# Value tiles spread over the gate groups, two gate slots, four weight-chunk slots

### What does this kernel compute?

```python
SHIFTS = (-32, -16, -4, -1, 1, 4, 16, 32)
xn = layernorm(x)                                   # first norm
v = einsum('bld,ed->ble', xn, value_W)              # 1024 x 1024
stacked = stack([v] + [roll(v, -s, axis=1) for s in SHIFTS], axis=2)
gates = sigmoid(einsum('bld,ed->ble', xn, gate_W))  # 9 x 1024 outputs
out = sum(stacked * gates.reshape(B, L, 9, D), axis=2)
x = x + layernorm(layernorm(out) * gamma + beta)
# second layer: quantized activations and ternary weights
xn = layernorm(x)
h = bit_linear(xn, w1); h = silu(depthwise_conv1d(h) + conv_b)
x = x + layernorm(bit_linear(h, w2))
# weight_quant: scale = 1 / mean(|w|); clip(round(w * scale), -1, 1) / scale
```

### What was edited?

The value product becomes a tenth unit of weights in front of the nine gates of each group. The first unit has ten tiles (halo and tiles 0 to 8), the next two have eight each and the last has seven. Norms of the later tiles are made during the group before and kept in DRAM untransposed; they are transposed as they come back. Value steps share the sequence of gate steps, and use the three sigmoid slots for their output. There are two gate slots instead of three, and four slots for chunks of w1 and w2 instead of two. Chunks for the mean come every second step from step 24 (before: every step from step 81).

```diff
-V_ORDER = list(range(8, NT)) + list(range(8)) + [HALO]
+V_ORDER = [HALO] + list(range(NT))
+NSTART = 10
+V_POS = [list(range(NSTART))] + [[8 * g + 2 + i for i in range(8) if 8 * g + 2 + i < NV] for g in range(1, 4)]
+NU = 10 * len(GROUPS)
 for _g, _tiles in enumerate(GROUPS):
+    USTART.append(len(STEPS))
+    for _k in V_POS[_g]:
+        V_STEP[_k] = len(STEPS)
+        STEPS.append(("v", _k))
     for _j in range(NJ):
...
+LN_AT = {}
+for _g in range(1, 4):
+    for _i, _k in enumerate(V_POS[_g]):
+        LN_AT[USTART[10 * (_g - 1)] + (12 if _g == 1 else 6) + 8 * _i] = _k
-T_ABS = 81
-T_TOT = T_ABS + NW + 3
+NWF = 4
+T_ABS = 24
+T_TOT = T_ABS + 2 * NW + 3
...
-    gate_t, gate_off = alloc("gate_t", [128, 3, DC, D], BF16)
+    wf, wf_off = alloc("wf", [128, NWF, D], F32)
+    gate_t, gate_off = alloc("gate_t", [128, 2, DC, D], BF16)
-    wf, wf_off = alloc("wf", [128, 2, D], F32)
+    xv, xv_off = alloc("xv", [128, D], F32)
+    x1b, _ = alloc("x1b", [128, D], BF16)
...
 @block.sync
+                for u in range(10, NU):
+                    if tick == USTART[u - 1] + 1:
+                        E.wait_ge(s_mm, USTART[u - 1])
+                        if u < 12:
+                            E.wait_ge(s_gst[u % 2], 16 * 5)
+                        E.wait_ge(s_gst[(u % 10) % 2], 16 * ((u % 10) // 2 + 1))
+                        E.dma_start(out=gate_t[:, u % 2], in_=vw_d if u % 10 == 0 else gw_d[u % 10 - 1]).then_inc(s_gld[u % 2], 16)
...
+                            E.dma_start_transpose(out=x1T[:, x1_slot(k)], in_=x1_d[V_ORDER[k]]).then_inc(s_x1t[x1_slot(k)], 16)
...
+                c, odd = divmod(tick - (T_ABS - 7), 2)
                 if 0 <= c < NW and not odd:
+                    if c >= NWF:
+                        E.wait_ge(s_wab, c - NWF + 1)
+                    E.dma_start(out=wf[:, c % NWF, :], in_=w_chunk(c)).then_inc(s_wld[c % NWF], 16)
+                c, odd = divmod(tick - (T_QUANT - 5), 2)
+                if 0 <= c < NW and not odd:
+                    if c >= NWF:
+                        E.wait_ge(s_wq8, c - NWF + 1)
...
 @block.gpsimd
+                for u in range(2, 10):
+                    if tick == max(USTART[u - 1] + 1, 5):
+                        E.wait_ge(s_mm, USTART[u - 1])
+                        E.wait_ge(s_gst[u % 2], 16 * (u // 2))
+                        E.dma_start(out=gate_t[:, u % 2], in_=gate_d[u - 1]).then_inc(s_gsw[u % 2], 16)
...
 @block.scalar
+                    if s >= 3:
+                        if STEPS[s - 3][0] == "v":
+                            E.wait_ge(s_vst[s % 3], vst_done(STEPS[s - 3][1])[s % 3][1])
+                        else:
+                            E.wait_ge(s_prod, STEPS[s - 3][6] + 1)
+                    if STEPS[s][0] == "v":
+                        E.activation(gr[:, s % 3, :], ps[:, u:u + 2, :], AF.Copy).then_inc(s_ev, 1)
...
-                    E.activation(wjunk[:], wf[:, c % 2, :], AF.Abs, accum_out=wpart[:, c:c + 1]).then_inc(s_wab, 1)
+                    E.activation(wf[:, c % NWF, :], wf[:, c % NWF, :], AF.Abs, accum_out=wpart[:, c:c + 1]).then_inc(s_wab, 1)
```

More of the change, by code:

```diff
@@ L51 @@
 ADDS = []
-for _s in STEPS:
-    ADDS.append((ADDS[-1] if ADDS else 0) + (1 if _s[1] else 0))
+for _s in G_NUM:
+    ADDS.append((ADDS[-1] if ADDS else 0) + (1 if STEPS[_s][2] else 0))
 NACC = 17
 SPACE = 7
-LAST = [max(n for n, s in enumerate(STEPS) if s[4] == q) for q in range(NQ)]
-CSTART = [GSTART[NJ * s[0] + NJ - 1] + 2 + SPACE * s[2] for s in (STEPS[n] for n in LAST)]
+LAST = [max(n for n in range(NG) if STEPS[G_NUM[n]][5] == q) for q in range(NQ)]
+CSTART = [G_STEP[STEPS[G_NUM[n]][1], NJ - 1, 0] + 2 + SPACE * STEPS[G_NUM[n]][3] for n in LAST]
 CHAIN_AT = {c: q for q, c in enumerate(CSTART)}
+LN_AT = {}
+for _g in range(1, 4):
+    for _i, _k in enumerate(V_POS[_g]):
+        LN_AT[USTART[10 * (_g - 1)] + (12 if _g == 1 else 6) + 8 * _i] = _k
 NW = 64
-T_ABS = 81
-T_TOT = T_ABS + NW + 3
+NWF = 4
+T_ABS = 24
+T_TOT = T_ABS + 2 * NW + 3
 T_QUANT = T_TOT + 6
-F0 = NG
+F0 = NS
 PER = [384] * 10 + [256]
@@ L234, in x1_slot, with x1t_done, gate_stationary @@
     def x1_slot(k):
-        return (k + 3) % 9
-    def stationary(t, i, kc):
-        return x1T[:, 8, kc, 63:65] if t == HALO else x1T[:, i, kc, :]
+        return 8 if k == 0 else (k - 1) % 9
+    def x1t_done(k):
+        return 16 * len([r for r in range(k + 1) if x1_slot(r) == x1_slot(k)])
+    def gate_stationary(t, kc):
+        return hx[:, kc, :] if t == HALO else x1T[:, t % 9, kc, :]
     def w_chunk(c):
@@ L244, in m_chunk, with wld_done, vst_done, v_needed @@
         return m1_d[:, c, :] if c < HC else m2_d[:, c - HC, :]
-    def vst_done(slot):
-        return 16 * (len([k for k in range(NV) if k % 6 == slot]) + (1 if (NV - 1) % 6 == slot else 0))
+    def wld_done(c, second):
+        return 16 * (c // NWF + 1 + (NW // NWF if second else 0))
+    def vst_done(k):
+        n = [0, 0, 0]
+        for r in range(k + 1):
+            n[V_STEP[r] % 3] += 32 if r == 0 else 16
+        return list(enumerate(n))
+    def v_needed(t, j):
+        if t == HALO:
+            return 1 if SHIFTS[j] > 0 else 0
+        if SHIFTS[j] == 0:
+            return t + 1
+        return t + 1 if SHIFTS[j] < 0 or t == NT - 1 else t + 2
     def x2st_done(q):
         return 16 * len([r for r in range(q + 1) if r % NACC == q % NACC and CHAIN_TILE[r] != HALO])
-    PAIR_V = NV
     with nc.Block() as block:
@@ L268, in _ @@
                 load_x(k)
[L269 to L272, removed]
+            for k in range(NSTART):
                 load_x(k + 4)
                 E.wait_ge(s_x1b, k + 1)
[L275 to L278, removed]
@@ L280, in load_v @@
-            def load_v(n):
-                if n < NG:
+                if k == 9:
+                    E.wait_ge(s_mm, 1)
+                    E.wait_ge(s_hx, 1)
+                E.dma_start_transpose(out=x1T[:, x1_slot(k)], in_=pr[:, k % 3, :]).then_inc(s_x1t[x1_slot(k)], 16)
+            for o, i in ((identf[:], identf_d), (identb[:], identb_d), (onesf[:], onesf_d), (convw[:], convw_d),
+                         (convb[:], convb_d), (mask[:], mask_d)):
+                E.dma_start(out=o, in_=i).then_inc(s_const, 16)
@@ L282, in load_v @@
+            stored = [-1]
+            def load_v(s):
+                if s < NS and STEPS[s][0] == "g":
+                    _, _, j, _, t, _, n = STEPS[s]
                     if n >= 6:
                         E.wait_ge(s_prod, n - 5)
-                    _, j, _, t, _ = STEPS[n]
-                    E.dma_start(out=vr[0:tile_p(t), n % 6, :], in_=token_rows(v_d, t, SHIFTS[j])).then_inc(s_vld[n % 6], 16)
[L287 to L290, removed]
@@ L291, in _ @@
-            for tick in range(F0 + FT + TAIL):
-                load_v(tick + 5)
[L294 to L311, removed]
+                    k = v_needed(t, j)
@@ new lines, in load_v @@
+                    if k > stored[0]:
+                        for slot, value in vst_done(k):
+                            E.wait_ge(s_vst[slot], value)
+                        stored[0] = k
+                    E.dma_start(out=vr[0:tile_p(t), n % 6, :], in_=token_rows(v_d, t, SHIFTS[j])).then_inc(s_vld[n % 6], 16)
+            for tick in range(5, F0 + FT + TAIL):
+                load_v(tick + 5)
+                for u in range(10, NU):
[5 more added lines that the diff above has]
+                        E.dma_start(out=gate_t[:, u % 2], in_=vw_d if u % 10 == 0 else gw_d[u % 10 - 1]).then_inc(s_gld[u % 2], 16)
+                k = LN_AT.get(tick + 3)
+                if k is not None:
+                    if k > NSTART:
+                        E.wait_ge(s_x1b, k)
+                    E.dma_start(out=xv[:], in_=token_rows(x_d, V_ORDER[k], 0)).then_inc(s_xv, 16)
+                for g in range(1, 4):
+                    for i, k in enumerate(V_POS[g]):
+                        if tick == G_STEP[g - 1, NJ - 1, i] + 2:
+                            E.wait_ge(s_mm, G_STEP[g - 1, NJ - 1, i] + 1)
+                            E.wait_ge(s_x1s, 16 * (k - NSTART + 1))
+                            E.dma_start_transpose(out=x1T[:, x1_slot(k)], in_=x1_d[V_ORDER[k]]).then_inc(s_x1t[x1_slot(k)], 16)
+                if tick == 30:
+                    E.dma_start(out=gamma[:], in_=gamma_d).then_inc(s_gmb, 16)
+                    E.dma_start(out=beta[:], in_=beta_d).then_inc(s_gmb, 16)
@@ L402, in _ @@
             E.wait_ge(s_ini, 1)
[L403 to L412, removed]
-                    if tick == GSTART[j - 2] + 1:
-                        load_gate(j)
+            E.dma_start(out=gate_t[:, 1], in_=gate_d[0]).then_inc(s_gsw[1], 16)
+            for k in range(NSTART):
+                deviation(k)
+            for tick in range(5, F0 + FT + TAIL):
+                for u in range(2, 10):
[3 more added lines that the diff above has]
+                        E.dma_start(out=gate_t[:, u % 2], in_=gate_d[u - 1]).then_inc(s_gsw[u % 2], 16)
+                if tick == 20:
```

(154 more changed lines are left out.)

148 lines of the change are left out of this document (58 added, 90 removed).

### Where does the old version spend its time?

One profiled execution on the slowest core, in us unless ns is written; L12 is line 12 of the kernel. 1 busy time (PEld: TensorE's weight loads), 2 busy tenths in 40 slices (PEclk: granted clock), 3 DMA queues, 4 the chain that ended last, 5 costly groups with the idle time before them and its releaser, 6 DMA issues.

```text
span 2418.3 us, 34545 instructions; the slowest of 8 cores (2405.0 to 2418.3 us)
## 1 busy us (share of the span) xinstructions
PE 2128.5 (88%) x10242; PEld 1002.8 (41%) x10242; DVE 1725.5 (71%) x2523; ACT 1002.6 (41%) x1360; POOL 409.1 (17%) x789
## 2 busy tenths in 40 slices
PE   0989999998887998898988866599999999999998
PEld 0334444443333433343433322255555555555553
DVE  1542555667775888876887788977987887887773
ACT  0223223255654444444444354444444444444430
POOL 1110000013232223302233123101101010000111
PEclk9999999999998999998999978899999999999999
DMA  9997877798886766777667712011111112101112
GB/s 189 297 275 183 214 202 200 250 295 300 273 292 223 264 235 217 255 265 252 245 224 251 227 63 70 31 49 49 49 36 49 51 34 67 49 27 53 36 53 70
DMA packets 186742, 390.90 MB, mean 162 GB/s; under 512 B 82840, under 2 KB 91288, under 8 KB 180412
## 3 DMA queue, kind: packets, MB, share of 16 engines
q1 hardware_dynamic: 152092, 283.53, 37.9%
q10 hardware_dynamic: 32592, 84.20, 9.2%
q0 software_dynamic: 1872, 20.97, 5.4%
HBM read 308.03 MB, written 84.18 MB: 162 GB/s over the span
## 4 chain that ended last, share of the span: by engine, by line
PE 36%; DVE 18%; issue 16%; POOL 8%; DMA 8%; SPq 6%; ACT 6%; DVEq 1%; ACTq 1%; POOLq 0%
PE ps L888 16%; PE ps L941 10%; PE ps L903 8%; DMA wf<-w_prep 7%; SPq L278 5%; DVE cv L558 3%; DVE hs L708 3%; DVE acc L552 2%; ACT gr L758 2%; DVE st L494 2%; POOL c_t L443 1%; ACT sq L823 1%; DVE cv L543 1%; ACT cv L772 1%; DVE mt L668 1%
## 5 line engine op out<-in xcount | busy, mean ns | idle before, releaser
L888 PE MATMUL ps<-gate_t,x1T 128*128 128x512 bf16 x4752 | 1065.1, 386 | 97.4 <-ACT gr L758 88.5
L888 PEld LDWEIGHTS ps<-gate_t,x1T 128*128 128x128 bf16 x4752 | 464.9, 99 | 697.0 <-issue 168.5
L903 PE MATMUL ps<-k3w,m_t 128*128 128x386 bf16 (+1 forms) x2816 | 527.1, 333 | 88.0 <-DVE cv L558 87.8
L941 PE MATMUL ps<-m_t,hs 128*128 128x512 fp8e4 x2048 | 489.3, 379 | 0.0
L758 ACT ACTIVATE gr<-ps 128x1024 bf16<-128x1024 f32 (+1 forms) x297 | 299.5, 1015 | 337.7 <-PE ps L888 257.5
L903 PEld LDWEIGHTS ps<-k3w,m_t 128*128 128x128 fp8e4 x2816 | 276.0, 100 | 329.9 <-issue 149.6
L538 DVE TENSOR_TENSOR pr<-gr,vr 128x1024 bf16<-128x1024 bf16 (+1 forms) x264 | 181.5, 687 | 303.2 <-ACT gr L758 294.3
L772 ACT ACTIVATE cv<-ps,cw_s 128x384 f32<-128x384 f32 (+1 forms) x352 | 200.5, 570 | 429.3 <-PE ps L903 400.4
L543 DVE SCALAR_TENSOR_TENSOR cv<-ps,cw_s,cv 128x384 f32<-128x384 f32 (+1 forms) x352 | 211.2, 600 | 160.7 <-ACT cv L772 160.5
L552 DVE TENSOR_TENSOR acc<-acc,pr 128x1024 f32<-128x1024 f32 (+1 forms) x264 | 321.4, 1218 | 0.0
L941 PEld LDWEIGHTS ps<-m_t,hs 128*128 128x128 bf16 x2048 | 200.0, 98 | 205.5
(11 more groups left out here) (81 smaller groups left out, 1236.2 us busy)
## 6 DMA issues: line engine op xcount, KB each, us to landing
vr<-v_dram SPq DMA_DIRECT2D x288, 256.0 KB, 6.0
wf<-w_prep SPq DMA_DIRECT2D x128, 512.0 KB, 5.1
gate_t<-gw_dram SPq DMA_DIRECT2D x27, 2048.0 KB, 10.4
gate_t<-gate_prep POOLq DMA_DIRECT2D x9, 2048.0 KB, 18.6
gw_dram<-gate_t ACTq DMA_DIRECT2D x9, 2048.0 KB, 11.4
acc<-x_tm SPq DMA_DIRECT2D x32, 512.0 KB, 8.1
xt<-x_tm SPq DMA_DIRECT2D x32, 512.0 KB, 6.5
x_dram<-acc ACTq DMA_DIRECT2D x32, 512.0 KB, 5.9
```

Of the source, the lines that this page charges most:

```text
L888: mm = E.matmul(ps[0:P, u + h, :], stationary(t, i, kc), gate_t[:, gi % 3, kc, 512 * h:512 * h + 512], start=(kc == 0), stop=(kc == DC - 1))
L903: mm = E.matmul(ps[:, 4 + f % 3, 0:w], m1_t[:, hc, 128 * kc:128 * kc + 128], k3w[p % 2][:, kc, 0:w], start=(kc == 0), stop=(kc == DC - 1))
L941: mm = E.matmul(ps[:, u + h, :], hs[p % 3][:, kc, 128 * tt:128 * tt + 128], m2_t[:, kc, 512 * h:512 * h + 512], start=(kc == 0), stop=(kc ...
```

### How long did it take before?

| quantity | value |
|---|---|
| median of 3 runs | 2423.6 us (2418.16 to 2441.88) |
| the profiled execution's own time | 2420.07 us |
| its span on the slowest core | 2418.3 us |
| TensorE matmul busy | 2128.5 us, 88% |
| VectorE busy | 1725.5 us, 71% |
| ScalarE busy | 1002.6 us, 41% |
| GpSimd busy | 409.1 us, 17% |
| mean granted TensorE clock, slowest core | 0.966 of full speed |
| chunk loads of w1 and w2 | 128 of 512 KB, median 5.1 us to landing |
| converting gate loads | 9 of 2048 KB, median 18.6 us to landing |
| stored gate copies | 9 of 2048 KB, median 11.4 us to landing |

### What was expected?

Transfers were taken to pace the early value tiles, and ScalarE's chunk waits and TensorE's PSUM waits to slow the later gates. 30 + 55 + 20 - 15 = 90 us saved gave 2333 us, range 2285 to 2390.

### Did it help?

Change in run time: -0.87%.

The changed kernel took 2401.6 us in the median (four executions) against 2422.4 us. The ratio is 0.9913 with a 95% interval of 0.9884 to 0.9942: faster, by 0.9%, where 3.7% was forecast. The profiled execution took 2401.07 us with a span of 2399.5 us on the slowest core; that of before had 2418.3 us.

A forecast was written before the change was run, and what follows sets the result against it.

The forecast's parts named there:

- the front: Value tiles before the gates: gates begin near 85 us instead of 199, later tiles cost 83 us, so about 30 us gained.
- 55 from TensorE's waits: Gates, 800 to 1200 us in the prediction's text: 55 of TensorE's 88.5 us waiting for ScalarE to empty PSUM come back.
- 20 from its clock: Gates, 800 to 1200 us in the prediction's text: TensorE's clock, 0.95 there, comes nearer 1.00, giving 20 us more.
- The charge for the first group: First group of gates: chunk loads add about 76 GB/s to 209 at DMA share 0.83, costing 15 us.
- The chunk waits: ScalarE in the gates: four chunk slots, asked for five to seven steps ahead, take away most of 210 us of waits.
- the chains' own waits stay: Gates: reason given for counting only 55 of TensorE's 88.5 us of waits for ScalarE as regained.
- The rival of the prediction: Gate loads some 5 us late, value tiles awaiting stores: 60 us or more lost, about 2440 us; slower by over 1%: 0.05.

### Why was the prediction wrong?

The direction was right and the size was not: 90 us were forecast, 20.8 came. The forecast was 30 us from the front, 75 from the gates of groups two to four (55 from TensorE's waits, 20 from its clock), less 15 in the first group; measured were 42.3, 18.6 and 41.5. So the 56 us missing in groups two to four are the main part of the miss, and the errors in the front and in the first group partly cancel. Stage by stage, on the slowest cores:

- **Starting the gates after ten value tiles.** Forecast 30 us, measured 42.3: the value units with the start went from 198.9 to 156.6 us. The ten first tiles took 37.0 us, not 50, and the later ones cost 3.5 us each (3.6 forecast). The start before them, which the prediction put at 33 us in both kernels, was 58.6 us before and 39.8 after.
- **The charge for the first group.** Forecast 15 us, measured 41.5: its gates went from 281.4 to 322.9 us. A DMA that fills up was right as one part (its share went from 0.83 to 1.01 from 200 to 400 us), and the charge too small. It was sized from the chunk loads alone. With 60 of the 64 chunk loads for the mean left out, the group still took 303.3 us, so they account for about 20 us. The other half was not isolated. The deferred norms' loads and stores now fall into this group too, and each gate load has one unit to land in instead of two. The trace shows one path: from 198 us on GpSimd issued five of the converted gate loads 13 to 21 us after TensorE had left their slot, each some 2 us behind a wait of 26 to 34 us for a deferred norm's statistics. A kernel with a third gate slot, or with these loads issued first, was not tried. Asking for the norms' inputs earlier did not help (324.6 us): VectorE's wait moved from them to the value tiles.
- **The chunk waits, the main cause of the miss.** The prediction took ScalarE's 210 us of waiting for weight chunks, and TensorE's 88.5 us of waiting for the sigmoid (both read from 400 to 1380 us, not from 800 to 1200 as its text has it), and counted 55 of the 88.5 back, "since the chains' own waits stay", and 20 more through the clock. The chunk waits did go, from 210 to 22 us, but groups two to four gained 18.6 us in place of 75. The failing step is that sentence: the chains' own waits did not stay, they grew, from 131 to 254 us over the whole execution (in groups two to four from 95 to 218). With no chunk to wait for, ScalarE came earlier to the next thing in its order, the end of a tile's norm chain, and stood there for GpSimd's scalars (7.0 us for one row of them), with the sigmoid that frees TensorE behind it. A run shows this for about half of the growth: with two chunk slots put back, and 320 us of chunk waits, the waits for the scalars were 186 us, 68 less. What the other 55 us came from is open; GpSimd now also serves the deferred norms in these groups.

That these waits held the gates back was shown by moving only the step at which ScalarE and VectorE take up the end of the chain, one to two steps later, with no work added or removed. The changed kernel fell from 2401.6 to 2295.9 us, ScalarE's waits for the two scalars in groups two to four from 218 to 13 us, and TensorE's for the sigmoid there from 72.6 to 13.5. The same edit in the kernel before brought 60 us, to 2359.9. Between the two kernels so edited the change is worth 64 us instead of 21, and in the gates of groups two to four 75 us (854.2 against 778.9; 67 by the medians of the eight cores), in place of 19. That is the size of the term that was forecast, for a kernel without the chain waits. That it comes out at the very number is luck: the whole change lies between these two kernels, and no run has the chains later and two chunk slots.

Put back alone, two chunk slots and the shorter lead made the changed kernel about 42 us slower (1.7%) and 0.85% slower than the one before. Only 14 of the 33 us between the two profiled executions lay in groups two to four (888.5 us in place of 874.5). So beside the chain waits the slots were worth 14 us there of the 75 forecast, and without them the change would have lost time.

The rival of the prediction, gate loads some 5 us late under a full DMA, value tiles held up by their stores, and chunk waits that persist, was partly real: of the 41.5 us in the first group TensorE waited 13.1 directly for converted gate loads, 17.4 for the sigmoid and 2.1 for a transposed norm, and its matmuls took 8.9 us longer at a lower clock (0.94 from 200 to 400 us against 1.00). The loads were issued late and not only slowed by a full DMA, which the rival did not name. Value tiles did wait for their stores, ScalarE 65 us for them in all, but the value units ran without a gap; what it cost the gates behind them was not isolated. The chunk waits did not persist, and the rival did not reach the 60 us that it needed.

### What carries over to other kernels?

Here the waits that one in-order engine had for different things stood in for each other: fewer chunk waits, more waits for GpSimd, and the reverse when the chain ends came later in the kernel before (chunk waits from 210 to 266 us). Before counting a wait's removal as a gain, read what the engine does next in its order and whether that would be ready by then; where the next partner needs several microseconds of small operations, as GpSimd did here, take its result up a step or two later in the program.

Here a stage that ran without a gap at a DMA share of 0.83 had no free room for the transfers that were moved into it (share 1.01): its loads came late in turn, and a longer lead for one kind moved the delay to another (VectorE's wait for value tiles went from 27.2 to 118.2 us). Look also at what an engine that issues loads may be standing for before it issues them.

### What did the runs show of the hardware that was not expected?

Gaps of some microseconds (the longest wait for the sigmoid was 5.7) went with a lower clock, and so cost TensorE twice. With 72.6 us of waits for the sigmoid in groups two to four, the mean granted clock was 0.93 to 0.96 and the matmuls were busy for 786 us; with 13.5 us, the clock was 0.97 to 1.00 and the same matmuls took 756 us. So of the 96 us that the later chains brought there, about 30 are matmul time at a higher clock. No run changes the clock alone.

GpSimd's operations on one column are uneven. In one norm chain of the changed kernel one of them took 0.21 us and another 1.76; the row of six came to 7.0 us, which is two steps of TensorE (3.475 us each).
